# A state-space layer and a routed expert layer on one core: the first stage's opening by tiles, a search for thresholds by two bits, and token lists with the group innermost

## The diff under test

In stage 1 the first chunk's front part is taken apart: the weights of the input projection and the first tokens are loaded ahead of the other weights, and TensorE waits for those two alone; u is made from each convolution's bank by Silu at once, and the projection XP sums tile by tile as they come; VectorE makes the positive part of softplus and the first `dbu`, and ScalarE makes the first three decays ahead of the Z evictions. After the last scan VectorE adds the last two partial sums in place of DMAs and scales the last scores; of the last output steps T and L come first. The wait for the stores of stage 1's rows moves to the end of stage 2. In stage 2 three candidates are compared in each of 15 steps in place of one in 30; the first seven steps compare the upper 16 bits of the scores in bf16. TensorE sums the 0/1 tiles by 24 matmuls into 24 columns and by 8 more into the three counts. In stage 3 the tiles of the lists hold the 16 groups innermost, so VectorE writes and reads them in step 1, and TensorE reads weights and columns in steps of 16 elements (32 bytes). ScalarE makes the upper parts of the first expert's weights, VectorE waits for the first gathers' issue before it makes the rest of them, and it builds the second expert's right-hand sides after the first shift.

```diff
             @block.sync
             def _(sp):
-                for dst, src in ((win, d["win"]), (wconv, d["wconv"]), (wx, d["wx"]), (wdt, d["wdt"]),
-                                 (wo, d["wo"]), (gate, d["gate"]), (vecs, d["vecs"]), (negA, d["alog"])):
-                    sp.dma_start(dst[:], src).then_inc(loaded, 16)
-
                 def load_xin(f, q):
...
 
+                sp.dma_start(win[:], d["win"]).then_inc(win_in, 16)
                 load_xin(0, 0)
+                for dst, src in ((wconv, d["wconv"]), (vecs, d["vecs"]), (wx, d["wx"]), (negA, d["alog"]),
+                                 (wdt, d["wdt"]), (wo, d["wo"]), (gate, d["gate"])):
+                    sp.dma_start(dst[:], src).then_inc(loaded, 16)
                 load_xin(1, 1)
...
-                sp.wait_ge(x1_out, 16 * n_chunks)
-                sp.wait_ge(x2_out, 16 * n_chunks)
...
+                                pool.wait_ge(dbu_done, 1)
                             if not (is_first(c) and n < 2):
                                 pool.wait_ge(scan_done, (c * NS + n - 1) * DT)
-                            pool.tensor_tensor(dbu[n % 2][:], du[q][:],
-                                               bb[part % 2][:, m:m + 1, :].to_broadcast([P, DT, CH]),
-                                               ALU.mult).then_inc(dbu_done, 1)
+                            if not (is_first(c) and n == 0):
+                                pool.tensor_tensor(dbu[n % 2][:], du[q][:],
+                                                   bb[part % 2][:, m:m + 1, :].to_broadcast([P, DT, CH]),
+                                                   ALU.mult).then_inc(dbu_done, 1)
                         for t, slot in ADD_AT.items():
-                            if slot == n + NS and P1 in groups:
+                            if slot == n + NS and P1 in groups and c < n_chunks:
                                 add_sum(c - 1, 1 - q, t)
...
+                                    router_scores(c)
                             elif what == "halo":
...
-                act.activation(negA[:], negA[:], ACT.Exp).then_inc(negA_ok, 1)
-                act.wait_ge(negA_ok, 1)
-                act.mul(negA[:], negA[:], -1.0).then_inc(negA_ok, 1)
-                act.wait_ge(negA_ok, 2)
+                act.preload_act_table_set("silu_and_others")
+
+                def make_negA():
+
+                    act.preload_act_table_set("natural_log_exp_and_others")
+                    act.activation(negA[:], negA[:], ACT.Exp).then_inc(negA_ok, 1)
+                    act.wait_ge(negA_ok, 1)
+                    act.mul(negA[:], negA[:], -1.0).then_inc(negA_ok, 1)
+                    act.wait_ge(negA_ok, 2)
...
                         if i == 0:
                             act.wait_ge(halo_ok, f + 1)
                         act.copy(xh[:, i, 3:], bank[:]).then_inc(done, 1)
+                    elif kind == "C" and is_first(f):
+                        if i == 0:
...
+                    elif kind == "D" and is_first(f):
+                        act.wait_ge(relu_ok, i + 1)
+                        act.activation(dl[q][:, i, :], bank[:], ACT.Abs, bias=vecs[:, 1, i:i + 1]).then_inc(done, 1)
...
                     if kind == "XP":
-                        silu_of_u(0, 0)
-                    evacuate(kind, i, -1, 0)
+                        make_negA()
+                    if kind != "Z":
+                        evacuate(kind, i, -1, 0)
                     if (kind, i) in (("D", 1), ("D", 3)):
                         soft_exp(0, 0, i // 2)
                         soft_ln(0, 0, i // 2)
+                for dt in range(DA_RING):
+                    decay(0, 0, 0, dt)
+                for i in range(4):
+                    evacuate("Z", i, -1, 0)
                 chunk(0, 0, (FR,))
                 chunk(1, 1, (FR, P1))
...
             def _(te):
-                te.wait_ge(loaded, 16 * 8)
-                te.wait_ge(ident_ok, 2)
-                te.wait_ge(conv_ok, 1)
...
-                        te.wait_ge(silu_u, f + 1)
...
+                    def steps_of(c, here, ahead):
+                        steps = [x for x in STEPS if (ahead if x[1] in AHEAD else GROUP[x[1]] in here)]
+                        if c == n_chunks:
+                            steps = [(0, kind, i) for _, kind, i in sorted(steps, key=lambda x: GROUP[x[1]] != P2)]
+                        return steps
+
+                    todo = steps_of(c, groups, ahead)
+                    used = steps_of(c - 1, before, FR in groups)
...
 
+                def project_first(k):
+
+                    te.wait_ge(out_of[FR], nth("C", k))
+                    if k == 0:
+                        te.sem_inc(te_passed, 1)
+                        te.wait_ge(loaded, 16 * 7)
+                    last = te.matmul(ht[0][0:48, :], wx[:, k, :], u[0][:, k, :], start=k == 0, stop=k == DT - 1)
+                    if k == DT - 1:
+                        last.then_inc(pe[FR], 1)
+
                 prev_of = {}
                 for kind, i in FRONT:
+                    if kind == "XP":
+                        project_first(DT - 1)
+                        te.wait_ge(ident_ok, 2)
+                        te.sem_inc(te_passed, 1)
+                        continue
...
+                    if kind == "C" and i > 0:
+                        project_first(i - 1)
...
@@ -774,11 +817,24 @@
                 last.then_inc(conv_ok, 1)
 
                 for dt in range(DT):
-                    dve.wait_ge(soft, dt // 2 + 1)
-                    dve.tensor_tensor(dl[0][:, dt, :], dl[0][:, dt, :], du[0][:, dt, :], ALU.add).then_inc(du_ok, 1)
+                    dve.wait_ge(pe[FR], nth("D", dt))
+                    dve.tensor_scalar(du[0][:, dt, :], spare[BANK["D", dt]][:], vecs[:, 1, dt:dt + 1], 0.0,
+                                      ALU.add, ALU.max).then_inc(relu_ok, 1)
+                for half_of in range(2):
+                    dve.wait_ge(relu_ok, 2 * half_of + 2)
+                    dve.sem_inc(dve_passed, 1)
+                    dve.wait_ge(soft, half_of + 1)
+                    for dt in (2 * half_of, 2 * half_of + 1):
+                        dve.tensor_tensor(dl[0][:, dt, :], dl[0][:, dt, :], du[0][:, dt, :], ALU.add).then_inc(du_ok, 1)
+                    for dt in (2 * half_of, 2 * half_of + 1):
+                        dve.wait_ge(du_ok, 3 * half_of + dt % 2 + 1 + half_of)
+                        dve.tensor_tensor(du[0][:, dt, :], dl[0][:, dt, :], u[0][:, dt, :], ALU.mult).then_inc(du_ok, 1)
+                dve.wait_ge(b_in[0], 16)
+                dve.sem_inc(dve_passed, 1)
+                dve.wait_ge(du_ok, 2 * DT)
                 for dt in range(DT):
-                    dve.wait_ge(du_ok, dt + 1)
-                    dve.tensor_tensor(du[0][:, dt, :], dl[0][:, dt, :], u[0][:, dt, :], ALU.mult).then_inc(du_ok, 1)
+                    last = dve.tensor_tensor(dbu[0][:, dt, :], du[0][:, dt, :], bb[0][:, 0, :], ALU.mult)
+                last.then_inc(dbu_done, 1)
 
                 def scan_tile(c, pos, n, dt):
...
+                def last_sums(c, q):
+
+                    dve.wait_ge(scaled, (c + 1) * N_ACT)
+                    dve.wait_ge(mac_done, (c + 1) * N_DVE)
+                    dve.wait_ge(acc_in, 16 * (c * (TILES - 1) + FIRST_LATE - 1))
+                    for t in range(FIRST_LATE, TILES):
+                        dve.wait_ge(last_summed, t - FIRST_LATE)
+                        dve.sem_inc(dve_passed, 1)
+                        dve.tensor_tensor(acc[q][:], acc[q][:], sum_tile(q, t)[:], ALU.add).then_inc(last_summed, 1)
...
+                def last_outputs(c, q):
+
+                    for m, b in (x for slot in sorted(MAC_AT) for x in MAC_AT[slot] if x[0] >= slot[0]):
+                        mac(c - 1, 1 - q, m, b)
+                    last_sums(c - 1, 1 - q)
+                    router(c, 0)
+                    for i in range(4):
+                        post1_step("Y", i, c, 1 - q)
+                    router(c, 1)
+                    for i in range(2):
+                        post1_step("O", i, c, 1 - q)
+                    layer_stats(c)
 
...
-                chunk(n_chunks, 0, (P1, P2), False)
+                last_outputs(n_chunks, 0)
...
+                sp.wait_ge(d["x1_out"], 16 * n_tok // CH)
+                sp.wait_ge(d["x2_out"], 16 * n_tok // CH)
...
+                for i in range(STEPS):
+                    for t in range(TRY):
+                        te.wait_ge(compared, i * TRY + t + 1)
+                        for s in range(SL):
+                            last = te.matmul(cols[:, t, :], over[t][:, s * P:(s + 1) * P], own[:],
+                                             start=s == 0, stop=s == SL - 1)
+                    last.then_inc(col_ok, 1)
+                    te.wait_ge(col_out, i + 1)
+                    if i == 0:
+                        te.wait_ge(spread_ok, 2)
+                    for e in range(E):
```

(160 more changed lines are left out.)

54 lines of the change are left out of this document (40 added, 14 removed).

## The program it belongs to

```python
# part 1: state-space layer (inner width 512, 16 states, convolution of 4), 8 sequences of 2048
x_, z = split(x @ in_proj.T)
u = silu(causal_conv4(x_) + conv_b)
dt_low, B, C = split(u @ x_proj.T)              # 16, 16, 16
delta = softplus(dt_low @ dt_proj.T + dt_b)
h = exp(delta * A) * h + delta * B * u          # step by step along the sequence
y = (sum over states of h * C) + u * D
x = layernorm(x + (y * silu(z)) @ out_proj.T)
# part 2: 8 experts, each takes its k = 2048 best tokens
scores = softmax(x @ gate_w.T)
vals, idx = top_k(scores.T, k)
t = layernorm(x[idx]) * ln_w + ln_b
out = (gelu(t @ fc1.T + b1) @ fc2.T + b2) * vals
x = layernorm(x.at[idx].add(out))
```

## Where the time went without the edit

| | before |
|---|---|
| time, median of 3 runs | 4482.48 us (4479.81 to 4485.28) |
| time of the profiled execution | 4495.45 us |
| span of the profiled execution | 4493.7 us |
| mean granted TensorE clock | 0.897 |
| TensorE matmul busy | 3641.8 us (81%) |
| VectorE busy | 3903.1 us (87%) |
| ScalarE busy | 3456.2 us (77%) |
| GpSimd busy | 3513.4 us (78%) |

### Profiler output for the unedited kernel

How to read it: one execution, slowest core, us unless ns; L and a number is a source line. 1 busy time by engine, 2 the same in 40 slices (tenths; PEclk the granted TensorE clock), 3 DMA queues, 4 the chain that set the end, 5 groups by cost and what they waited for, 6 DMA issues and landing times. The chain is left out here.

```text
span 4493.7 us, 57414 instructions
## 1 busy us (share of the span) xinstructions
PE 3641.8 (81%) x19154; PEld 2548.8 (57%) x19154; DVE 3903.1 (87%) x4971; ACT 3456.2 (77%) x5860; POOL 3513.4 (78%) x1714
## 2 busy tenths in 40 slices
PE   7888888888888888888888888888753299999990
PEld 3455555555555555555555555555542288888880
DVE  4999999999999999999999999999984777677645
ACT  5888988888888888888988988888860156565655
POOL 3889999998999899999988999899870266666543
PEclk8889999999999999999998999999865599999995
DMA  2666666665666666666666666666642133333328
GB/s 74 142 146 159 156 153 158 157 160 144 153 154 155 152 163 155 151 163 149 152 150 150 155 156 157 154 155 159 144 113 35 52 60 74 63 62 60 65 30 304
DMA packets 179904, 594.77 MB, mean 132 GB/s; under 512 B 33424, under 2 KB 99088, under 8 KB 128160
## 3 DMA queue, kind: packets, MB, share of 16 engines
q0 software_dynamic: 70368, 335.06, 38.6%
q1 hardware_dynamic: 104640, 239.32, 15.5%
q10 hardware_dynamic: 4608, 16.78, 0.9%
HBM read 221.47 MB, written 68.68 MB: 65 GB/s over the span
## 5 line engine op out<-in xcount | busy, mean ns | idle before, releaser
L433 POOL TENSOR_TENSOR dbu<-du,bb 128x2048 f32<-128x2048 f32 x512 | 2399.6, 4721 | 219.9 <-DVE h L793 190.1
L793 DVE TENSOR_TENSOR_SCAN h<-da,hlast,dbu 128x512 f32<-128x512 f32 x1536 | 1876.6, 1266 | 30.7 <-POOL dbu L433 19.7
L485 ACT ACTIVATE da<-dl,negA 128x512 f32<-128x512 f32 x2048 | 1397.6, 693 | 217.1 <-DVE h L793 213.6
L719 PE MATMUL ht<-ident,h 128*128 128x128 f32 x8192 | 1228.0, 299 | 341.0 <-ACT pair L504 178.0
L719 PEld LDWEIGHTS ht<-ident,h 128*128 128x128 f32 x8192 | 1026.8, 154 | 755.8 <-DVE h L793 324.6
L793 DVE TENSOR_TENSOR_SCAN h<-da,dbu 128x512 f32<-128x512 f32 x512 | 594.5, 1206 | 14.1 <-ACT da L485 10.1
L504 ACT ACTIVATE pair<-ht,ct 128x512 f32<-128x512 f32 x768 | 512.7, 682 | 88.1 <-PE ht L719 85.9
L649 PE MATMUL spare<-xin,win 128*128 128x512 f32 x1024 | 496.0, 615 | 14.4 <-DVE conv L773 12.0
L655 PE MATMUL spare<-xh,conv 128*128 128x512 f32 x1024 | 463.1, 595 | 1.5 <-ACT dl L518 0.8
L801 DVE SCALAR_TENSOR_TENSOR pair<-ht,ct,pair 128x512 f32<-128x512 f32 x544 | 394.3, 730 | 59.8 <-PE ht L719 59.8
L1202 POOL DMA_INDIRECT sums<-ot,idx x128 | 221.8, 1733 | 167.2 <-DVE ot L1491 138.0
(11 more groups left out here) (165 smaller groups left out, 5730.9 us busy)
## 6 DMA issues: line engine op xcount, KB each, us to landing
acc<-pair POOLq DMA_DIRECT2D x192, 1024.0 KB, 7.3
bb<-b_rows SPq DMA_DIRECT2D x128, 1024.0 KB, 5.1
acc<-acc POOLq DMA_DIRECT2D x64, 1024.0 KB, 8.6
dl<-du POOLq DMA_DIRECT2D x62, 512.0 KB, 7.7
xin<-in_xt SPq DMA_DIRECT2D x32, 512.0 KB, 8.3
xres<-in_x SPq DMA_DIRECT2D x32, 512.0 KB, 8.8
x_scores<-xres SPq DMA_DIRECT2D x32, 512.0 KB, 3.0
sums<-xres SPq DMA_DIRECT2D x32, 512.0 KB, 4.1
```

The lines of the kernel that those rows point to most:

```text
L433: pool.tensor_tensor(dbu[n % 2][:], du[q][:], bb[part % 2][:, m:m + 1, :].to_broadcast([P, DT, CH]), ALU.mult).then_inc(dbu_done, 1)
L485: act.activation(da[DA_SLOT[m]][:], dl[q][:, dt, :], ACT.Exp, scale=negA[:, dt, n:n + 1]).then_inc(exp_done, 1)
L719: last = te.transpose(ht[HT_SLOT[m]][:, dt * P:(dt + 1) * P], h[n % 2][:, dt, b * P:(b + 1) * P], ident[:])
L793: dve.tensor_tensor_scan(h[n % 2][:, dt, :], da[DA_SLOT[n * DT + dt]][:], dbu[n % 2][:, dt, :], start, ALU.mult, ALU.add).then_inc(scan_do ...
```

## Expected

VectorE was taken to bound stage 1's chunks and TensorE to be full in stage 3. Gains of 71 us in the seams and stage 3, less 10 us for strided reads, left 61: 4421 us, range 4396 to 4448.

## On the chip

The edit hardly moved the run time (-0.49%).

| | before | after |
|---|---|---|
| time, median of 5 runs each | 4483.91 us (4479.81 to 4487.17) | 4464.91 us (4454.83 to 4467.12) |
| ratio after to before | | 0.9951 (95% interval 0.9940 to 0.9963) |
| span of the profiled execution | 4493.7 us | 4464.1 us |
| mean granted TensorE clock | 0.897 | 0.902 |
| TensorE matmul busy | 3641.8 us | 3693.0 us |

The kernel became 0.49% faster, some 19 us, where 61 were forecast; 4464.9 us is above the forecast's range of 4396 to 4448. The profiled execution of before is 12 us above its own median, so the two spans differ by 29.6 us and not by 19.

What follows compares the result with a forecast made beforehand.

Steps and rivals of the forecast that it cites:

- the opening: Start of stage 1, up to the first scans: 16 us less, with the Z evictions holding back the rest.
- the end of stage 1: After the last scan: 7 us from VectorE adds replacing DMA sums, 6 us from hiding the wait for the stores.
- the setup of stage 2: Work in stage 2 ahead of its search: 2 us less.
- search: Stage 2's 30 rounds of about 86 us become steps of 3.7 us (bf16) and 4.6 (f32), together 63: 23 less.
- the start of stage 3: Before the expert matmuls: 11 us less from one-hot tiles and right-hand sides, 6 us from gathers and statistics.
- strided list reads: Stage 3's full TensorE stretch: 896 list matmuls read at steps of 32 bytes, unpriced by any row; 10 us allowed.
- its extreme: Stage 3: strided weight loads make list matmuls four times as long, adding some 80 us; slower overall got 0.03.

## Review

### Why the prediction was wrong

The prediction summed 71 us of gains at the places where one engine waits for another (the opening and the end of stage 1, the setup of stage 2 and its search, the start of stage 3), took 10 us off for strided list reads, and forecast 61 us less, with 35 to 86 us as the range. Those places gave 67 us, but the strided reads took 46, and 19 us are left between the medians (4483.9 to 4464.9 us). That 67 stands so near to 71 is in part luck: the search gave 9 us more than forecast and the other places 13 less, as told below.

- **The step that failed: the price of the strided list reads.** Stage 3's lists are built by matmuls with bf16 weights of 128 columns and 32 moving columns. With the group innermost, both operands are read in steps of 32 bytes. The prediction knew of it, had no row that priced it, and allowed 10 us, or 11 ns for each of 896 matmuls. Measured, 64 of them take 4.42 us in place of 1.76, so 66 ns from one to the next in place of 25: 896 times 41 ns is 37 us in a stretch that TensorE fills but for 1.5 us. **This is the main cause of the small gain**: with the lists' layout alone put back, the stretch fell from 844.0 to 799.3 us (before: 798.1) and the kernel took 4434.2 us, though its first list costs VectorE the old time again; that is a ratio of 0.9874 to later runs of the kernel before (4491.0 us), where the whole change has 0.9951 to the earlier ones.
- The page SBUF — State Buffer of the Trainium skill (Door 1: The DMA port swizzle) says that SBUF has lines of 16 bytes, that each access which crosses to a new line pays, and that bf16 can be strided for free by up to 8 elements. The step here is 16 elements, and the traces agree that it costs: 60 to 66 ns against 25; that the lines are the reason, no run here shows. The prediction had named strided loads only as its extreme, four times as long and 80 us, and kept them out of its range. A doubling of the 30 ns that it read off a run of 32 matmuls in 0.96 us (25 from one start to the next) would have been 27 us; the list matmuls alone cost 37.
- **A part of it that the prediction did not have at all: the clock.** Behind a run of 64 strided list matmuls TensorE falls from 2.4 to 1.2 GHz for a while; f32 matmuls there take 0.41 us in place of 0.28. The trace records seven such falls in the stretch, and its mean granted clock is 0.98 in place of 1.00. With the seven runs split into two of 32 each, the clock stayed at 1.00 and the stretch was 9.5 us shorter (834.5 us), with the same strides. So some 36 of the 46 us are the list matmuls' own length and some 10 the clock.
- **The gain on VectorE was sized right, and most of it had no use.** With all operands in step 1 a one-hot tile takes 1.22 us in place of 2.28, as forecast. The Trainium skill states on the page VectorE: DVE Perf Modes (What auto-detection actually checks) that the engine takes two elements a cycle if every tensor is 16-bit with step 1 or -1; the trace agrees with 1219 against 2284 ns. But 56 of the 64 tiles are made beside TensorE's full stretch: there VectorE's busy time fell from 536 to 469 us and nothing came of it.
- **The search gained 32 us, 23 were forecast.** The steps were estimated at 3.7 us in bf16 and 4.6 in f32; they took 3.1 and 3.9. TensorE's counts of the first two candidates run beside the next comparison.
- **The start of stage 3 gained 14 us, 17 were forecast.** The first list came 10.0 us sooner (11 forecast), the gathers, statistics and first normalisation 4.4 us (6 forecast): VectorE's wait for the issue of the gathers let go after the first one, and two of the others still took 2.88 and 1.88 us beside VectorE's weight split, where an undisturbed one takes 0.95.
- **The setup of stage 2 gained 0.2 us, 2 were forecast.** VectorE's copy of the scores' upper halves, which the kernel before doesn't make, takes 2.56 us of it.
- **The opening gained 12 us, 16 were forecast.** The first scan came 14.2 us earlier, but the fourth decay stands behind the Z evictions and two evictions of the next chunk in ScalarE's order, and TensorE makes the Z tiles only 10.5 us earlier. That the Z evictions hold back the rest was forecast, but not by how much.
- **The end of stage 1 gained 8 us, 13 were forecast.** The wait for the stores (6 us) is gone as forecast. The turning of the sums began 10.5 us after VectorE's last product in place of 14.6: the two additions were done 5.7 us after it, but the router's matmuls, placed ahead of the turning, took 3.55 us, and their bank was free only after VectorE had read it. The first half of the output projection then took 6.37 us in place of 3.72, so about 2 of these 4 us were given back.

### What to carry to other kernels

A layout has a reader as well as a writer. Before a tile is turned for the engine that writes it, ask which engine bounds the stretch in which it is read, and price the reader's steps there by a run of its own; here VectorE was freed of 67 us beside TensorE's full stretch, which nobody waited for, and TensorE paid 46. The new layout gained 11 us at the first list, which TensorE's stretch does not cover; a kernel with the new layout for that list alone was not run. Where a cost has no row, let the range hold the worst price that you can name, and don't put a token sum in its place.

### What the runs showed of the hardware

- A bf16 matmul of 128 weight columns and 32 moving columns starts every 25 ns when both are packed; steps of 32 bytes make it 62 ns for the weights alone, 60 for the columns alone and 66 for both. The two costs hardly add up, so packing one operand gives nearly nothing: 840.3 and 841.9 us for the stretch, against 844.0 with both strided and 799.3 with both packed.
- TensorE can be almost without idle time (1.5 of 844 us) and still lose its clock. Behind a run of 64 strided list matmuls (4.0 to 4.4 us) it ran at 1.2 GHz, where packed runs of 64 (1.76 us) and strided runs of 32 (2.3 us) kept 2.4 GHz. It is no fixed rule: the first run of 64 in the stretch was strided in four kernels, and a fall followed it in one of them, that with the columns alone strided.
